# Hop 4 of a graph network: products with a count matrix and three bfloat16 parts of the rows, in place of gathered rows

**Profiler page.** The page is one execution under the profiler, slowest core; times in us unless marked ns, Lnnn a source line. Parts: engine busy times, 40 slices in busy tenths (PEclk is TensorE's granted clock), DMA queues, the critical chain, the costliest instruction groups (busy, mean ns, idle before and its releaser), DMA issues.

```text
span 3122.0 us, 38065 instructions
## 1 busy us (share of the span) xinstructions
PE 2496.7 (80%) x13192; PEld 1876.7 (60%) x13192; DVE 1393.5 (45%) x3940; ACT 441.7 (14%) x938; POOL 1237.8 (40%) x1303
## 2 busy tenths in 40 slices
PE   4577777867676565799599989888888889999999
PEld 3456565646555554578355655577777766666665
DVE  8887776856576574424722231122222222221122
ACT  0201111120000000233311023200000011323322
POOL 0277777747777775100100000277777730000000
PEclk9989989888787887699799989999999999989999
DMA  3234434343434433000222210477777730000001
GB/s 100 64 102 134 130 111 137 104 142 105 137 105 138 138 103 112 20 15 1 90 68 68 74 34 29 132 209 209 209 208 209 210 89 0 21 10 11 11 11 41
DMA packets 104868, 299.78 MB, mean 96 GB/s; under 512 B 22174, under 2 KB 39574, under 8 KB 103306
## 3 DMA queue, kind: packets, MB, share of 16 engines
q0 software_dynamic: 74080, 220.55, 24.5%
q1 hardware_dynamic: 30633, 77.27, 7.4%
HBM read 257.26 MB, written 40.47 MB: 95 GB/s over the span
## 4 chain that ended last, share of the span: by engine, by line
PE 53%; DMA 18%; DVE 14%; issue 6%; POOL 5%; ACT 2%; DVEq 1%; POOLq 0%; SPq 0%; ACTq 0%
PE ps L1054 15%; PE ps L508 10%; DMA rows<-table,src_i 10%; DMA NN<-table,src_i 7%; PE ps L1026 7%; PE ps L1123 4%; POOL rows L452 4%; PE ps L925 3%; PE ps L936 3%; DVE onehot L627 2%; DVE NN L1583 2%; DVE NN L1571 1%; PE ps L824 1%; POOL NN L452 1%; PE ps L789 1%
## 5 line engine op out<-in xcount | busy, mean ns | idle before, releaser
L452 POOL DMA_INDIRECT rows<-table,src_i x936 | 911.3, 974 | 874.9 <-issue 772.9
L508 PE MATMUL ps<-onehot,rows 128*128 128x128 f32 x4160 | 659.2, 303 | 239.9 <-DMA rows<-table,src_i 210.8
L508 PEld LDWEIGHTS ps<-onehot,rows 128*128 128x128 f32 x4160 | 621.4, 214 | 360.1 <-issue 236.6
L508 PE MATMUL ps<-onehot,NN 128*128 128x128 f32 x2496 | 315.3, 280 | 75.8 <-DMA NN<-table,src_i 64.5
L645 DVE TENSOR_TENSOR AS<-AS,ps 128x256 f32 (+1 forms) x156 | 79.6, 510 | 660.6 <-PE ps L508 660.6
L508 PEld LDWEIGHTS ps<-onehot,NN 128*128 128x128 f32 x2496 | 290.3, 191 | 100.8 <-issue 76.5
L627 DVE TENSOR_SCALAR onehot<-iota_w,rel,wgt 128x128 f32<-128x128 f32 x1272 | 344.4, 362 | 3.6 <-DVE iota_w L667 2.4
L452 POOL DMA_INDIRECT NN<-table,src_i x312 | 296.5, 950 | 95.1 <-PE ps L508 49.0
L824 PE MATMUL ps<-NN 128*128 128x500 bf16 x416 | 170.5, 410 | 120.6 <-DVE NN L1572 106.0
L1054 PE MATMUL ps<-AS,WA 128*128 128x400 f32 (+1 forms) x768 | 258.1, 498 | 10.9 <-ACT NN L1267 5.0
L1054 PEld LDWEIGHTS ps<-AS,WA 128*128 128x128 f32 x768 | 147.7, 193 | 119.9 <-ACT NN L1267 5.6
(11 more groups left out here) (331 smaller groups left out, 2585.3 us busy)
## 6 DMA issues: line engine op xcount, KB each, us to landing
adjacency<-NN SPq DMA_DIRECT2D x8, 2550.0 KB, 9.1
rows<-table,src_i POOLq DMA_INDIRECT x936, 3.6
onehot<-adjacency SPq DMA_DIRECT2D x20, 510.0 KB, 3.6
WA<-adjacency SPq DMA_DIRECT2D x20, 510.0 KB, 3.6
table<-NN SPq DMA_DIRECT2D x10, 640.0 KB, 3.3
table<-rows SPq DMA_DIRECT2D x6, 1024.0 KB, 4.3
NN<-table,src_i POOLq DMA_INDIRECT x312, 3.7
WA<-in_experts SPq DMA_DIRECT2D x6, 768.0 KB, 4.2
```

What stands on the lines that cost most here:

```text
L452: nc.gpsimd.indirect_dma_start(slot_of(h, j, k), None, table[h - 1][:, :], bass.IndirectOffsetOnAxis(index, 0)).then_inc(gathered[h - 1][( ...
L508: mm = nc.tensor.matmul(EDGE[j % 2][:, c * P:(c + 1) * P], row[:, c * P:(c + 1) * P], onehot[:, j % 2 * U + k, :], start=(k == 0 and c == ...
```

**Timings so far.**

| | us |
|---|---|
| median of three runs (3124.56 to 3128.04) | 3127.14 |
| the profiled execution | 3124.0 |
| its span | 3122.0 |
| mean granted TensorE clock | 0.919 |

**Task.**

```python
def _gin_agg(h, src, dst, eps, n_nodes):
    agg = segment_sum(h[src], dst, num_segments=n_nodes)
    return (1.0 + eps) * h + agg
h = _gin_agg(xn, src, dst, eps1, n)       # hop 3, rows of 256
h = relu(h @ W1a + b1a)
h = relu(h @ W1b + b1b)                   # hidden rows, 512 wide
h = _gin_agg(h, src, dst, eps2, n)        # hop 4, rows of 512
h = relu(h @ W2a + b2a)
out = h @ W2b + b2b                       # added to x
```

**Modification.** Hop 4 takes the way of hop 3. ACT copies each turned tile twice: in float32 into `staged` (in `WA` from column 3072, four buffers) and as bfloat16 into `hidden16`, where all three parts of all 25 tiles are kept (tiles 0 to 4 in `rows`, 5 to 8 in `VB`, 9 to 24 in `NN`). Since `NN` holds `HT` until w1b is done, only 9 tiles (`EARLY`) are turned during w1b; the other 16 are turned beside the first four pieces. DVE and POOL split them through two buffers `remainder2`. SP stores each tile to `table[3]`, which the general pass alone reads, and loads the 40 pieces again. The four chunks use four banks, `EDGE` and `TV`. DVE's multiplication by 1 + eps and the bias into `X` stand behind the split and ahead of the adds.

The diff, cut: declarations of semaphores, and the waits of the general gather (`gather_general`, which now waits for the row stores in hop 4), are left out.

```diff
-RING = {1: 2, 2: 2, 3: 2, 4: 4}
+RING = {1: 2, 2: 2, 3: 2, 4: 2}
...
+        staged = WA[:, 3072:5120].rearrange("p (b d) -> p b d", d=HID)
+        remainder2 = WA[:, 0:1024].rearrange("p (b d) -> p b d", d=HID)
+        def hidden16(t):
+            home, i = (rflat, t) if t < 5 else (VB, t - 5) if t < 9 else (NN, t - 9)
+            return home[:, 768 * i:768 * i + 768].bitcast(BF16).rearrange("p (s d) -> p s d", d=HID)
...
+        EARLY = 9
+        A_W1B = A_MIX1 + 2 * T + 2 * SLICES * HC + EARLY
+        TURNS = [[9, 10]] + [[11, 12, 13, 14], [15, 16, 17, 18], [19, 20, 21, 22], [23, 24]]
...
-            sp.wait_ge(stream_ready, 1)
-            load(sp, WA[:, 3072:5120], a["w2a"], w2a_loaded)
-            for q in range(QUADS):
-                n = min(4, T - 4 * q)
-                sp.wait_ge(table_sbuf[3], 4 * q + n)
-                load(sp, rows_of_table(3, 4 * q, 4 * q + n), rows[:, 4 * (q % 2):4 * (q % 2) + n, :], quad_written[q % 2])
-            sp.wait_ge(w1_used, 1)
-            load(sp, WA[:, 0:1024], a["w2b"], w2b_loaded)
+            def store_hidden(t):
+                sp.wait_ge(table_sbuf[3], t + 1)
+                load(sp, table[3][t * P:(t + 1) * P, :], staged[:, t % 4, :], row_stored[t % 4])
+            sp.wait_ge(at_ready, 2)
+            load_piece(0)
+            load_piece(1)
+            for t in range(EARLY):
+                store_hidden(t)
+            sp.wait_ge(pa_full, A_W1B)
+            load_piece(2)
+            load_piece(3)
+            for t in TURNS[0]:
+                store_hidden(t)
+            for i in range(4, PIECES):
+                if i < 8:
+                    for t in TURNS[i - 3]:
+                        store_hidden(t)
+                if i == 10:
+                    for slot in range(4):
+                        sp.wait_ge(row_stored[slot], 16 * len(range(slot, T, 4)))
+                    sp.wait_ge(hidden_rest, T)
+                    load(sp, WA[:, 3072:5120], a["w2a"], w2a_loaded)
+                    sp.wait_ge(hidden_lo, T)
+                    load(sp, WA[:, 0:1024], a["w2b"], w2b_loaded)
+                sp.wait_ge(piece_used, PIECES + i - 3)
+                load_piece(i)
...
             gather_general(pool, 3)
-            gather_pass(pool, 4)
+            for t in range(T):
+                pool.wait_ge(hidden_rest, t + 1)
+                nc.gpsimd.tensor_copy(hidden16(t)[:, 1, :], remainder2[:, t % 2, :]).then_inc(hidden_mid, 1)
+            gather_general(pool, 4)
...
-            done = wide(w1b, HT, HC, ends, then=lambda s, ends: [turn_hidden(t, ends) for t in tiles_of(s - 1)])
-            for t in tiles_of(SLICES - 1):
-                turn_hidden(t, done)
-            pe.sem_inc(w1_used, 1)
+            done = wide(w1b, HT, HC, ends, then=lambda s, ends: [turn_hidden(t, ends) for t in tiles_of(s - 1) if t < EARLY])
+            def hidden_products():
+                banks = [EDGE[0], EDGE[1], TV[0], TV[1]]
+                pe.wait_ge(pv_free, V_MIX1)
+                for t in TURNS[0]:
+                    turn_hidden(t, done)
+                for i in range(PIECES):
+                    b, q = divmod(i, GROUPS)
+                    turns = TURNS[i + 1] if i + 1 < len(TURNS) else []
+                    pe.wait_ge(piece_loaded[i % 4], 16 * (PIECES // 4 + i // 4 + 1))
+                    if b == 0:
+                        pe.wait_ge(hidden_lo, (q + 1) * GROUP)
+                    for c in range(HC):
+                        if q == 0 and b > 0:
+                            pe.wait_ge(hidden_added, HC * (b - 1) + c + 1)
+                        f = slice(c * P, (c + 1) * P)
+                        for n in range(GROUP):
+                            t = q * GROUP + n
+                            for part in range(3):
+                                mm = nc.tensor.matmul(banks[c][:, 0:SLABW], hidden16(t)[:, part, f], pieces[i % 4][:, n, :],
+                                                      start=(t == 0 and part == 0), stop=(t == T - 1 and part == 2))
+                        if c == HC - 1:
+                            mm.then_inc(piece_used, 1)
+                        elif q == GROUPS - 1:
+                            mm.then_inc(chunk_done, 1)
+                        if c < len(turns):
+                            turn_hidden(turns[c], done)
+            hidden_products()
+            product_pass(pe, 4, general=True)
             pe.wait_ge(at_ready, 3)
-            product_pass(pe, 4)
-            pe.wait_ge(at_ready, 4)
             pe.wait_ge(w2a_loaded, 16)
             wide(w2a, AT, HC, None)
...
             def hidden_rows(tiles):
                 for t in tiles:
-                    if t % 4 == 0 and t >= 8:
-                        act.wait_ge(quad_written[t // 4 % 2], 16 * (t // 8))
+                    if t >= 4:
+                        act.wait_ge(row_stored[t % 4], 16 * (t // 4))
+                        act.wait_ge(hidden_rest, t - 3)
                     o = A.next()
-                    nc.scalar.copy(rows[:, t % 8, :], o[:, :]).then_inc(pa_free, 1)
+                    nc.scalar.copy(staged[:, t % 4, :], o[:, :]).then_inc(table_sbuf[3], 1)
+                    nc.scalar.copy(hidden16(t)[:, 0, :], o[:, :]).then_inc(pa_free, 1)
                     act.wait_ge(pa_free, A.n)
-                    act.sem_inc(table_sbuf[3], 1)
+                    act.sem_inc(hidden_hi, 1)
...
             wide(HT, b1a, HC)
             act.wait_ge(stream_ready, 1)
-            wide(AT, b1b, HC, then=lambda s: hidden_rows(tiles_of(s - 1)))
-            hidden_rows(tiles_of(SLICES - 1))
+            wide(AT, b1b, HC, then=lambda s: hidden_rows([t for t in tiles_of(s - 1) if t < EARLY]))
+            hidden_rows(range(EARLY, T))
             wide(HT, b2a, HC)
...
             attention_into_stream()
             dve.sem_inc(stream_ready, 1)
-            for g in range(GROUPS):
-                dve.wait_ge(table_sbuf[3], (g + 1) * GROUP)
-                st.add(nc.vector.tensor_scalar(part_of(AT, g), part_of(AT, g), eps_c[:, 1:2], None, ALU.mult))
-            st.settle()
+            def split_hidden():
+                def low_part(t):
+                    dve.wait_ge(hidden_mid, t + 1)
+                    nc.vector.tensor_tensor(hidden16(t)[:, 2, :], remainder2[:, t % 2, :], hidden16(t)[:, 1, :],
+                                            ALU.subtract).then_inc(hidden_lo, 1)
+                for t in range(T):
+                    if t >= 2:
+                        low_part(t - 2)
+                        dve.wait_ge(hidden_lo, t - 1)
+                    dve.wait_ge(hidden_hi, t + 1)
+                    dve.wait_ge(table_sbuf[3], t + 1)
+                    nc.vector.tensor_tensor(remainder2[:, t % 2, :], staged[:, t % 4, :], hidden16(t)[:, 0, :],
+                                            ALU.subtract).then_inc(hidden_rest, 1)
+                for t in range(T - 2, T):
+                    low_part(t)
+            def hidden_sums():
+                for g in range(GROUPS):
+                    st.add(nc.vector.tensor_scalar(part_of(AT, g), part_of(AT, g), eps_c[:, 1:2], None, ALU.mult))
+                st.add(nc.vector.tensor_tensor(X[:, :, :], X[:, :, :], b2b_b.unsqueeze(1).to_broadcast(nodes_wide), ALU.add))
+                st.settle()
+                banks = [EDGE[0], EDGE[1], TV[0], TV[1]]
+                for b in range(SLABS):
+                    base = dve.value_load(slab_base[0:1, b:b + 1], min_val=0, max_val=WIDE - SLABW)
+                    for c in range(HC):
+                        if c < HC - 1:
+                            dve.wait_ge(chunk_done, (HC - 1) * b + c + 1)
+                        else:
+                            dve.wait_ge(piece_used, PIECES + (b + 1) * GROUPS)
+                        if b:
+                            dve.wait_ge(hidden_added, HC * (b - 1) + c + 1)
+                        win = AT[:, c, bass.ds(base, SLABW)]
+                        nc.vector.scalar_tensor_tensor(out=win, in0=banks[c][:, 0:SLABW], scalar=dense_ok, in1=win,
+                                                       op0=ALU.mult, op1=ALU.add).then_inc(hidden_added, 1)
+                dve.wait_ge(hidden_added, HC * SLABS)
+            split_hidden()
+            hidden_sums()
+            add_pass(dve, st, 4, general=True)
             dve.sem_inc(at_ready, 1)
-            add_pass(dve, st, 4)
-            dve.sem_inc(at_ready, 1)
-            st.do(nc.vector.tensor_tensor(X[:, :, :], X[:, :, :], b2b_b.unsqueeze(1).to_broadcast(nodes_wide), ALU.add))
```

More of the change, by code:

```diff
@@ L185, in build @@
         table_written = [sem(f"table_written{h}") for h in range(3)]
-        quad_written = [sem("even_quad_written"), sem("odd_quad_written")]
+        row_stored = [sem(f"row_stored{i}") for i in range(4)]
+        hidden_hi, hidden_rest, hidden_mid, hidden_lo = sem("hidden_hi"), sem("hidden_rest"), sem("hidden_mid"), sem("hidden_lo")
+        chunk_done, hidden_added = sem("chunk_done"), sem("hidden_added")
```

(19 more changed lines are left out.)

**After the run.** The edit saved 3.6% of the run time.

The changed kernel takes 3013.35 us (median of four runs, 3010.55 to 3016.56) against 3126.82 of the kernel before: a ratio of 0.9638, interval 0.9626 to 0.9649. Faster by 113 us, as forecast: 3016, within 3003 to 3038. The profiled execution took 3010.55, its span is 3008.8. Lines are numbered anew: L1127 is the count product of hop 4, L1076 the turns, L1341 and L1342 ACT's two copies, L1980, L778 and L1971 the split, L1987 the multiplications by 1 + eps, L1988 the bias into `X`, L2001 the adds, L1090 the wide products (w1b, w2a).

What follows compares the result with a forecast made beforehand. POOL's issue of 416 gathers (520 us) was taken to bound hop 4. Product start 1993.4 plus terms, chiefly 414.0 of matmuls, put w2a at 2424.9 against 2535.46, 110.6 us less: 3016 us, range 3003 to 3038.

Steps and rivals of the forecast that it cites:

- What bounded hop 4: Hop 4 before the change: POOL's issue of 416 gathers at 1.25 us, 520 us, sets the stage; TensorE waits for rows.
- Start of the products: From w1b's end to hop 4's first product: 9 fewer early turns, less bank waits, plus two turned tiles; start at 1993.4.
- The three groups of early turns: Turns during w1b: ACT's second copy loses some 0.5 us in each group, 1.5 in all (bounds 0 and 5.3).
- The products: Hop 4's main term: 2400 bfloat16 matmuls, 408 wide, at hop 3's 0.1725 us each, weight loads hidden, 414.0 us.
- The split: Slab 0: ACT, DVE and POOL split tiles fast enough; tile 24's last part ready about 10.0 us into piece 3.
- The wait at slab 1: Before piece 5: TensorE waits once, 4.1 us, for DVE's split, multiplications, bias and first add.
- The clock loss behind it: Matmuls after the slab 1 wait: lowered granted clock costs 1.8 us more, as after a wait in hop 3.
- turns: Beside the first pieces: turning 14 tiles at 0.47 us each costs TensorE 6.6 us, not hidden.
- loss in slab 0: Slab 0's products: the split of late tiles costs TensorE 0.5 us in all.
- The end: Last matmul to w2a: last add and general pass steps, 2.85 us, plus 1.5 of slow first products (bounds 0 and 3).
- Pieces and row stores: Hop 4's 40 piece loads and SP's row stores: nobody waits for them, cost nothing.
- The slower rivals: Hop 4: low clock (3342 if throughout, 2.5%), exposed weight loads (3251, 1%), general pass gathering (over 3500, 0.5%); together 4%.

**Why the prediction was right, step by step.**

*What bounded hop 4.* Right, and shown: with half the matmuls the kernel before kept its time, and its gathers their pace.

*Start of the products.* 1992.70 measured, 1993.4 predicted. Another execution of the same kernel has 1995.51, because the work ahead moved; counted from the first w1a product it is 142.8 us in both (from 1849.93 and 1852.75), and 143.1 was predicted (from 1850.28). The three groups of early turns cost 0.3 us more than before, not 0.5 (from 1923.39 to 1925.12, 1.73 against 1.41).

*The products, 414.0 us.* Right. 0.1723 a matmul, with a weight load for each that is recorded with 98 ns and hidden beside the matmuls, and the run with two parts takes off what 800 of them cost (138, less 4.5 for the longer wait).

*The split.* Tile 24's last part was ready at 2038.85, 9.9 us after the start of piece 3; 10.0 was predicted. No piece of slab 0 waited. Doubling the cast and taking a 512-wide subtraction for the other two steps were the right sizes (1.011 and 0.69). That cast has no fixed price: without the third part's subtractions it took 0.62, and 1.88 beside the multiplications. Doubling held because DVE begins a subtraction some 0.15 us ahead of a cast here, as it does in hop 3, where such casts of 256 columns took 0.53; the prediction did not say so.

*The wait at slab 1.* 3.9 us, 4.1 predicted, for the reason given: moving the bias removes it, another instruction on DVE lengthens it by its own length. The clock loss behind it was mis-sized, 3.0 us (365.27 less 362.25) against 1.8. In the stretch that I took it from the earlier trace rows the clock was full again after 3.7 us of matmuls; here it was low for longer, as the window from 2054.5 to 2062 at 0.61 shows (0.50 up to 2059.5). The loss does not grow with the wait: with two parts it is 2.1 us behind 8.4 (243.74 against 241.67 for the same 1400 matmuls without a wait). Why it is 1.8 in one place and 3.0 in another is open. The other terms were each a little too large and made up for it, which is luck: turns 6.1 in place of 6.6, no loss in slab 0 in place of 0.5, the start, the wait and the end 0.2 to 0.5 less.

*The end.* 2.4 us against 2.85. At w2a's start 85.9 us for 256 records against 84.23 at full clock, 1.7 lost; 1.5 predicted. The sum puts this loss ahead of w2a's start, it falls behind it; and it was won back further on, where 32 wide products took 10.77 us in place of the 12.46 before. No term of the prediction has that.

*Pieces and row stores.* No wait for either in the trace: right. The slower rivals did not appear: no stretch of low clock in the products but the one foreseen, no exposed weight load, no gather after hop 2.

The sum was 110.6 us in one profiled execution, the two profiles differ by 113.4 (3124.0 and 3010.55), and the start of w2a by 113.3.

**What to carry to other kernels.**

When a stage is paced by one engine's issue of many small transfers (here 416 gathers, 1.25 us each), count what the same result costs as dense products on an engine that waits for them: the sum is the number of matmuls times the pace (here 2400 x 0.1725 = 414.0 us of 430.4), and little else. Work that used to lie free beside another stage (here a bias of 6.8 us) must be looked at again when its engine gets a new deadline: in front of the first add it cost 6.9 us, behind it nothing. An idle hole is priced by its length and by the slow clock behind it, here 3.9 and 3.0 us.

**What the hardware did that I had not expected.**

A bfloat16 weight load of 128x128, recorded with 98 ns, did not bound matmuls that followed one another at 45 ns. The kernel before with half the matmuls in hop 4 ran them at a mean clock of 0.61 where the full number had 1.00, so that TensorE's busy time was still 382 us for half the work, against 422. The loss behind a wait for DVE was the same 3.0 us after 3.9 and after 7.4 us, and 2.1 after 8.4 in the run with two parts. And a POOL cast of 128x512 from SBUF to SBUF took 0.62 us when DVE was idle as it began, 1.01 when DVE had begun a subtraction 0.15 us before, and 1.88 when DVE had begun a multiplication 0.14 us before.
